# Loading x in parts of 4 and 12 batches, and the order of setup and first projections in a two-layer gated cross-attention block

### Which function is being tuned?

```python
x = x + jnp.tanh(g_xattn[0]) * _L0_xattn_ref(_layernorm(x, axis=-1), ctx_768, mask_BxS_bk0, L0_xattn_Wq, L0_xattn_Wkv)
x = x + jnp.tanh(g_ffn[0]) * _L0_ffn_ref(_layernorm(x, axis=-1), L0_ffn_gate_w, ...)   # top 2 of 8 experts per batch
x = x + jnp.tanh(g_xattn[1]) * _L1_xattn_ref(_layernorm(x, axis=-1), ctx_768, L1_xattn_w_q, ...)
x = x + jnp.tanh(g_ffn[1]) * _L1_ffn_ref(_layernorm(x, axis=-1), L1_ffn_w1, ...)

def _layernorm(x, axis=-1, eps=1e-05):
    m = jnp.mean(x, axis=axis, keepdims=True)
    v = jnp.var(x, axis=axis, keepdims=True)
    return (x - m) / jnp.sqrt(v + eps)

def _L0_xattn_ref(x, y, pad_mask, Wq, Wkv):        # 16 heads of 16
    q = (x @ Wq.T).reshape(B, N, H, d).transpose(0, 2, 1, 3)
    kv = (y @ Wkv.T).reshape(B, N2, 2, H, d).transpose(2, 0, 3, 1, 4)
    k, v = (kv[0], kv[1])
    attn = jnp.einsum('bhnd,bhmd->bhnm', q * scale, k)
    attn = jnp.where(pad_mask[:, None, :, None], attn, jnp.float32(-1000000000.0))
    attn = jax.nn.softmax(attn, axis=-1)
    out = jnp.einsum('bhnm,bhmd->bhnd', attn, v)
    return out.transpose(0, 2, 1, 3).reshape(B, N, C)
```

### Which lines change?

x comes in parts of 4 and 12 batches instead of 2 and 14. The second part is no longer issued right behind the first, but behind ScalarE's copy of the turned query weights. The square root of the second part moves on ScalarE behind step -1. On VectorE the statistics and the addition of epsilon for it stay ahead of step -1; the reciprocal and the mask product move behind it.

```diff
--- before.py
+++ after.py
@@ -303,6 +303,7 @@
         x_final = sem("x_final")
         stored = sem("stored")
 
+        SOON = 4
         EXP = 3 * CHUNKS
         FILL = 16 * HG // 2
         HEAD_PAIRS = NH // 2
@@ -335,7 +336,7 @@
         def y_taken(k):
             return 7 * (k // TOP) + 2 * (k % TOP) + 2
 
-        ROOTS = ((0, slice(0, 2)), (0, slice(2, B)), (1, GROUPS[0]), (1, GROUPS[1]),
+        ROOTS = ((0, slice(0, SOON)), (0, slice(SOON, B)), (1, GROUPS[0]), (1, GROUPS[1]),
                  (2, slice(0, 12)), (2, slice(12, B)), (3, GROUPS[0]), (3, GROUPS[1]))
 
         with nc.Block() as block:
@@ -623,23 +624,27 @@
                     act.wait_ge(biased_made, k + 1)
                     act.activation(act_hid[k % TOP], act_hid[k % TOP], ACT.Gelu).then_inc(act_made, 1)
 
-                for part, batches in enumerate((slice(0, 2), slice(2, B))):
+                def load_x(part, batches):
                     act.dma_start(x[:, batches, :], t["x"][batches, :, :].rearrange("b s c -> s b c"))\
                         .then_inc(x_in[part], 16)
+
+                load_x(0, slice(0, SOON))
                 root(0)
                 act.wait_ge(wq_turned, 4)
                 act.activation(wq[:].rearrange("p c (o n) -> p c o n", o=G),
                                rows_ps[:, 0, :].rearrange("p (c o n) -> p c o n", c=G, o=G), ACT.Copy)\
                     .then_inc(weights_made, 1)
+                load_x(1, slice(SOON, B))
                 act.wait_ge(wkv_turned, 8)
                 for i, w in ((0, wk), (1, wv)):
                     act.activation(w[0:HI, 0, :], st_ps[0:HI, 0, i * C:(i + 1) * C], ACT.Copy).then_inc(weights_made, 1)
                     act.activation(w[0:LO, 1, :], st_ps[0:LO, 1, i * C:(i + 1) * C], ACT.Copy).then_inc(weights_made, 1)
                 step(0, -2)
+                step(0, -1)
                 root(1)
                 act.wait_ge(small_in, 5 * 16)
                 act.activation(tg[:], gates, ACT.Tanh).then_inc(weights_made, 1)
-                for b in range(-1, B + 1):
+                for b in range(B + 1):
                     step(0, b)
                 read_sums(B - 1)
                 gelu(0)
@@ -1139,7 +1144,7 @@
                     if n >= 1:
                         dve.wait_ge(xnT_ps, n)
                     if n < B:
-                        dve.wait_ge(scaled_made, 1 if b < 2 else 2)
+                        dve.wait_ge(scaled_made, 1 if b < SOON else 2)
                         scale = scaled[:, b:b + 1]
                     else:
                         dve.wait_ge(rstd_made, 5 if b < 12 else 6)
@@ -1436,8 +1441,8 @@
                         dve.bn_aggr(mv[:, b, :], stats0[:, b, :]).then_inc(mv_done, 1)
 
                 dve.wait_ge(x_in[0], 16)
-                x_stats(slice(0, 2))
-                add_eps(0, mv_done, 2)
+                x_stats(slice(0, SOON))
+                add_eps(0, mv_done, SOON)
                 dve.wait_ge(mask_turned, 1)
                 dve.tensor_copy(keep[:], rows_ps[0:S, 1, 0:B]).then_inc(keep_made, 1)
                 invert(0)
@@ -1448,7 +1453,7 @@
                 dve.tensor_copy(turn[:, 0:S], ident[0:S, 0:S]).then_inc(presets, 1)
                 step(0, -2)
                 dve.wait_ge(x_in[1], 16)
-                x_stats(slice(2, B))
+                x_stats(slice(SOON, B))
                 add_eps(1, mv_done, B)
                 for r in range(RING):
                     dve.memset(stack[r][:, NH * SW:], 0.0).then_inc(presets, 1)
@@ -1456,12 +1461,13 @@
                     dve.memset(v[p][:, :, 0:NH * VS].rearrange("p k (h w) -> p k h w", w=VS)[:, :, :, D], 1.0)\
                         .then_inc(presets, 1)
                     dve.memset(v[p][:, :, NH * VS:], 1.0).then_inc(presets, 1)
-                invert(1)
-                mask_rows(1)
                 dve.wait_ge(biases_turned, 1)
                 dve.tensor_copy(eb1[:].rearrange("p e f -> p (e f)"), st_ps[:, 2, 0:E * FT]).then_inc(biases_made, 1)
                 dve.tensor_copy(fb1[:], st_ps[:, 2, E * FT:E * FT + FT]).then_inc(biases_made, 1)
-                for b in range(-1, B + 1):
+                step(0, -1)
+                invert(1)
+                mask_rows(1)
+                for b in range(B + 1):
                     step(0, b)
 
                 add_hidden_bias(0)
```

### Where does the old version spend its time?

One profiled execution on the slowest core, in us unless ns is written; L12 is line 12 of the kernel. 1 busy time (PEld: TensorE's weight loads), 2 busy tenths in 40 slices (PEclk: granted clock), 3 DMA queues, 4 the chain that ended last, 5 costly groups with the idle time before them and its releaser, 6 DMA issues.

```text
span 962.4 us, 22181 instructions
## 1 busy us (share of the span) xinstructions
PE 901.0 (94%) x8619; PEld 683.6 (71%) x8619; DVE 626.5 (65%) x1359; ACT 458.8 (48%) x933; POOL 94.2 (10%) x73
## 2 busy tenths in 40 slices
PE   4699999999898999999999989999999988699996
PEld 3467777777567988888898757777777765466664
DVE  3768888888853433333334568888888876457886
ACT  2346666766544221111122346666756554656663
POOL 0010101010100000000000001010100100023452
PEclk9779999999979999999999979999999999979999
DMA  5567676667644534344442545556555450000001
GB/s 132 108 153 150 141 156 140 145 136 154 129 125 150 178 137 169 133 168 139 152 155 70 112 106 98 118 128 123 125 113 104 80 101 3 1 2 1 17 18 34
DMA packets 92670, 105.98 MB, mean 110 GB/s; under 512 B 8819, under 2 KB 84019, under 8 KB 92467
## 3 DMA queue, kind: packets, MB, share of 16 engines
q1 hardware_dynamic: 89251, 102.62, 44.2%
q10 hardware_dynamic: 3316, 1.95, 0.8%
HBM read 57.10 MB, written 1.64 MB: 61 GB/s over the span
## 4 chain that ended last, share of the span: by engine, by line
PE 89%; DVE 6%; issue 2%; DMA 2%; ACT 1%; POOL 0%; SPq 0%; DVEq 0%; ACTq 0%
PE st_ps L927 11%; PE rows_ps L832 10%; PE o_ps L866 8%; PE st_ps L849 8%; PE st_ps L912 6%; PE rows_ps L912 6%; PE st_ps L725 5%; PE st_ps L726 4%; PE rows_ps L957 4%; PE a_ps L786 4%; PE a_ps L788 4%; PE o_ps L780 3%; PE st_ps L975 3%; PE a_ps L975 2%; DVE rowmax L1259 2%; PE a_ps L815 2%
## 5 line engine op out<-in xcount | busy, mean ns | idle before, releaser
L1259 DVE TENSOR_REDUCE rowmax<-rows_ps 100x2 f32<-100x722 f32 x256 | 232.4, 908 | 76.8 <-PE rows_ps L832 72.5
L556 ACT ACTIVATE probs<-st_ps 128x400 f32<-128x400 f32 (+1 forms) x384 | 164.8, 505 | 104.1 <-PE st_ps L849 103.6
L832 PE MATMUL rows_ps<-stack 96*128 96x361 bf16 x512 | 127.1, 331 | 20.0 <-DVE rowmax L1259 18.9
L481 POOL TENSOR_TENSOR parts<-krest,parts 128x722 bf16<-128x722 f32 x32 | 47.5, 1483 | 732.1 <-ACT parts L529 732.1
L927 PE MATMUL st_ps<-expert_w,stack 128*100 x512 | 115.9, 379 | 0.0
L849 PEld LDWEIGHTS st_ps<-stack 99*128 99x128 bf16 x1536 | 85.7, 100 | 23.6 <-DMA stack<-mT 4.7
L849 PE MATMUL st_ps<-stack 99*128 99x100 bf16 x1536 | 95.5, 212 | 3.8 <-DMA stack<-mT 3.5
L927 PEld LDWEIGHTS st_ps<-expert_w,stack 128*100 128x100 f32 x512 | 83.1, 167 | 22.2
L624 ACT ACTIVATE stack<-stack 128x800 f32<-128x800 f32 x32 | 27.8, 870 | 144.2 <-DVE stack L1320 144.2
L832 PEld LDWEIGHTS rows_ps<-stack 96*128 96x128 bf16 x512 | 40.8, 101 | 74.2 <-DVE rowmax L1259 50.4
L866 PE MATMUL o_ps<-probs,v 128*32 128x100 f32 (+1 forms) x3072 | 91.3, 256 | 0.0
(11 more groups left out here) (164 smaller groups left out, 1377.1 us busy)
## 6 DMA issues: line engine op xcount, KB each, us to landing
stack<-parts SPq DMA_DIRECT2D x256, 172.9 KB, 4.5
stack<-in_e_w SPq DMA_DIRECT2D x21, 1024.0 KB, 5.1
parts<-in_e_w SPq DMA_DIRECT2D x11, 1024.0 KB, 5.2
expert_w<-in_e_w SPq DMA_DIRECT2D x16, 512.0 KB, 4.6
context<-in_ctx SPq DMA_DIRECT2D x32, 192.0 KB, 3.6
context<-in_ctx SPq DMA_DIRECT2D x32, 78.8 KB, 3.8
expert_w<-in_f_w SPq DMA_DIRECT2D x2, 1024.0 KB
out_x<-x SPq DMA_DIRECT2D x16, 100.0 KB
```

The lines of the kernel that those rows point to most:

```text
L556: act.activation(probs[c % P_BUFS][0:rows, kt, :], st_ps[0:rows, kt, 0:CHUNK * S], ACT.Exp, scale=SCALE).then_inc(exp_done, 1)
L832: last = pe.matmul(rows_ps[:, j, 0:SC], stack[r][0:SROWS, of_head(h, 0, 128)], stack[r][0:SROWS, of_head(h, S, SC)], start=True, stop=True)
L1259: dve.tensor_reduce(rowmax[:, i:NH:HG], rows_ps[0:S, :, 0:SC], AX.X, ALU.max).then_inc(rows_read, 1)
```

### How fast was the old version?

| | |
|---|---|
| time, median of 3 runs | 962.97 us (962.42 to 965.56) |
| time of the profiled execution | 964.23 us |
| its span | 962.4 us |
| TensorE matmul busy | 901.0 us (94%) |
| VectorE busy | 626.5 us (65%) |
| ScalarE busy | 458.8 us (48%) |
| chain that ended last | TensorE 89%, VectorE 6%, issue 2%, DMA 2%, ScalarE 1% |
| mean granted TensorE clock | 0.961 |

### What was predicted before the run?

In the first 40 us a chain of waits, neither TensorE nor the DMA engines, bounds the kernel. Gains of 3.0 + 4.3 = 7.3 us, less 0.7 us, give 963.0 - 6.6 = 956.4 us, range 952.5 to 960.5.

### What happened to the run time?

Run time went down by 0.59%.

The changed kernel takes 960.11 us (median of 17 runs, 955.54 to 963.73), the kernel before, run beside it, 965.56 us (17 runs, 962.42 to 971.12). The ratio is 0.9941 with a 95% interval of 0.9926 to 0.9956: 5.7 us faster (4.2 to 7.1). The time itself lies just under the upper end of the predicted range (960.5 us), since the kernel before, measured beside it, was slower than the 962.97 us from which the forecast started. The profiled execution of the changed kernel has a span of 960.8 us; the granted TensorE clock is 0.957 on average, TensorE matmuls are busy for 908.4 us (901.0 before), VectorE for 626.2 us.

What follows compares the result with a forecast made beforehand.

Steps and rivals of the forecast that it cites:

- the first term: Setup: with less early x, key and value weights land near 8 us; 3 us of TensorE's 4.36 us wait go.
- second term: Ahead of batch 1's projection: TensorE's 7.33 us wait behind the square root goes, VectorE's statistics remain; gain 4.3 us.
- nothing absorbs them: After the setup: both shifts lie in one chain and TensorE is nearly always busy, so 3.0 + 4.3 = 7.3 us stay.
- the 0.7 us that the forecast took off: Deduction from 7.3 us, because stack transfers and SyncE's issues don't all move along.
- The rival: Low TensorE clock moves onto 15 us more of full work: about 7 us lost, end at 964 us; no separate chance given.

### Why was the prediction right on the total and wrong on one of its two terms?

The forecast was 956.4 us against 963.0 us, a gain of 6.6 us: 3.0 us from key and value weights that land earlier, 4.3 us from the new order (the square root for the second part of x, called the root here, behind the projection of batch 1 instead of ahead of it), less 0.7 us for the transfers into the stack. Measured were 5.7 us (4.2 to 7.1). The total was right, its division wrong, and that the total came out so near is partly luck: the first term was too small, and of the second nothing can be measured.

**Main cause: the second part of x no longer shares the DMA engines with the key and value weights.** With the parts of 4 and 12, the late issue and the old order of root and projections, the kernel took 958.7 us, ratio 0.9935 (0.9914 to 0.9956), which is 6.3 us (4.3 to 8.3) and the whole of the gain. The parts of 4 and 12 alone, both issued at the start, gave 0.9986 (0.9962 to 1.0011). So the late issue itself is worth some 4.9 us (1.8 to 8.1) with the old order, and 5.8 us (3.7 to 7.9) with the new one, where both parts early gave 1.0001 (0.9986 to 1.0017); both are estimates from the ratios. The weights land 5.1 us after their issue instead of 9.2 us, TensorE turns them at 6.79 us instead of 10.96 us, and all that follows moves with it. With both parts of x early the weights took 10.6 to 10.7 us. The Trainium skill, page "DMA: Bandwidth & Descriptors", section "Queues, rings and completion order", says that each DMA engine takes turns, packet by packet, between the queue rows that have work for it. The traces agree: x and the weights are issued from different queues, and the weights' time to landing follows the amount of x in flight beside them (5.1 us with 400 KB, 9.2 us with 1,600 KB in parts of 2 and 14, 10.7 us with 1,600 KB in parts of 4 and 12).

**The first term, earlier weights, was too small: 3.0 us forecast, 4.2 us measured** in the changed kernel at the copy of batch 0's query projection (17.75 to 13.58 us). The forecast let the weights land near 8 us and charged the larger first part of x ahead of the copy of the query weights. In the trace the wait of 4.36 us shrank to nearly nothing (the weights' first matmul starts as the turns of the query weights end, at 6.8 us), and the two more batches of statistics cost the copy of the query weights 0.55 us (6.64 to 7.19 us), during which TensorE was turning the other weights anyway. Two batches less in the second part add 0.8 us (from the start of its statistics to the copy of batch 1's projection it is 9.92 us with 14 batches and 9.1 us with 12, in the old order); the forecast had these 0.7 us in its second term. What the gain has beyond that isn't separated, since the clock moves single executions by as much as 1.5 us in the setup alone.

**The second term, 4.3 us from the new order, was wrong: of what the order was to bring nothing can be measured in the end.** The forecast took away TensorE's wait of 7.33 us for the copy behind the square root, and counted 4.3 us, since VectorE still had 12 batches of statistics to do. That step itself was described rightly. The wait fell to 0.23 us, and from the start of the statistics to the copy of batch 1's projection it is 5.39 to 5.40 us in all four kernels with the new order, against 9.92 us before: 4.5 us, of which 3.7 us are the order's (9.1 us with 12 batches in the old order). The failed step was "nothing absorbs them". With x late, the old order gives a ratio of 0.9935 and the new one 0.9941; with x early, 0.9986 and 1.0001; with extra matmuls in TensorE's waits, 0.9934 and 0.9933. The three intervals leave room for a gain by the order of 1.9, 1.4 and 2.7 us (estimates from the ratios), not for 4.3 us.

Where it goes can be followed in the traces, from the start of the second part's statistics on, since the executions reach that point at different times by the clock alone. The lead of the new order over the old one is still 4.5 us (x late), 5.0 us (x early) and 3.7 us (waits filled) at the first pair of row scores. At the third pair it is 1.6, 2.3 and 2.2 us. From the first to the third pair the four kernels with the old order take 3.3 to 3.4 us, those with the new order 6.1 to 6.4 us (4.9 us with the waits filled). Three things are to be seen there, and what each costs by itself is not shown:

1. *The stack of batch 0.* The row scores of step 0 need both batch 1's projection, which TensorE does ahead of them, and the copies of batch 0's split q and k into the stack. These start when batch 0 is split, whatever stands in step -1, and with the new order the scores start 7.3 to 7.6 us after the first of them (21.76 to 29.05 us in the changed kernel). Without the wait for the root TensorE gets there first and waits: 0.84 us in the changed kernel, 3.51 us with the mask product moved, 3.43 us with x early, 1.82 us with the waits filled. In the old order it never waited there. So the stack bounds what the order can bring.
2. *The root itself.* Moved behind step -1 it comes due at the first row maximum: the reciprocal waited 1.13 us for it, the mask product took 1.17 us where it had taken 0.17 us, and the maximum started at 31.15 us, 1.6 us after its scores. The slow mask product ran beside a GpSimd subtraction (29.74 to 31.20 us). The Trainium skill, page "SBUF — State Buffer", section "SBUF: two separate sides", says that a VectorE operation with two inputs in SBUF and a GpSimd operation that reads SBUF need the same pair of ports, which the first to start holds for its whole instruction while the other is blocked. The trace agrees: the product ended within 0.03 us of GpSimd's instruction, and took 0.17 us where no such instruction ran beside it. Moving the product one step later brought 1.0 us at the first maximum and nothing at the third pair of scores (35.41 and 35.49 us).
3. *The granted clock.* In all four kernels with the new order TensorE stood idle ahead of the row scores, for 0.8 to 3.5 us; in the changed kernel the low level came only behind a second wait, 1.54 us for the first row maximum. The projection of batch 2 that follows took 1.81 to 1.91 us in all four, mostly or wholly at 1.2 GHz. In the kernel before and the three others with the old order there was no such idle time ahead of the scores, and it took 1.05 to 1.13 us, at 2.4 GHz. This takes 0.8 us there and about as much from the matmuls around it. The Trainium skill, page "TensorE: Matmul & The Clock Gate", Part 1, says that a monitor halves the clock by how busy the engine has been; the traces agree in direction. That the idle time caused the low level is read from eight traces, not shown: the extra matmuls couldn't fill the wait for the stack.

The 1.6 to 2.3 us that are left at the third pair go later, or don't show in the ratios. With x early they are gone at the maxima of batch 1; with x late they are still there (1.7 and 2.3 us), and steps 14 and 15 take 1.9 to 2.0 us from every kernel with the new order and nothing from those with the old one, by a low clock that lasts longer. Whether the order is the cause of that is not shown. Of the 0.7 us that the forecast took off for the stack transfers and SyncE, the thought was right and the size wrong by several times.

**The rival was right in kind.** The prediction gave as the strongest way to the other side that earlier, denser work moves the low clock onto 15 us more of full work, for about 7 us and 964 us in the end. From 20 to 30 us the two kernels were granted nearly the same clock, 0.73 before and 0.72 after, but TensorE was busy for 1.72 us of it before and for 8.92 us after: the low level that used to fall on idle time falls on work. In step 0 it cost some 1 to 2 us (an estimate from the matmuls of item 3), and the whole not 7.

### What carries over to other kernels?

A large load that nobody needs yet can hold up a small load that is on the path, even from another queue (here by 4 us): issue it behind the last small one. Before taking away a wait in the fill of a pipeline, look for the next thing that the same engine will need there (here the stack of batch 0, started earlier and not moved by the change), since a gain is only as long as the slack to it. A wait taken from TensorE can come back one step later, and the work behind it may then run at half the clock. To compare two traces, count from the last point up to which they run the same instructions, and follow the lead to the end: here one pair had drawn apart by 1.4 us before the change in order began, and some 2 us went more than 200 us later.

### What did the runs show of the hardware?

The same setup instructions ran at different granted clocks in different executions: the projection of batch 0 took 1.10 us in one and 1.90 us in another, 1.5 us at the end of it. So a difference of 2 us between two single traces says little; the place where a lead settles and the ratio of many runs have to be read together. Also unexpected: a 0.17 us VectorE product took 1.17 us beside a GpSimd subtraction of 1.46 us, in two kernels (the changed one and the one with both parts of x early), and 0.17 us again where it was moved away from it.
